# Turning the cross-attention probabilities on TensorE in row tiles of 64 and 48 queries, two heads at a time, in a new order of the slot

## The chip, the cores and the metric

The kernel runs on one core of one Trainium2 chip. The metric is the device time of one execution in microseconds (us); lower is better. Five engines work side by side and are tied together by semaphores: TensorE (PE; its weight loads are PEld in the trace), VectorE (DVE), ScalarE (ACT), GpSimd (POOL) and the queue of SyncE (SP), which here only issues transfers.

## What is computed

One decoder layer in float32 with a layer norm behind each part: self attention (16 heads of 64), cross attention (16 heads of 16 over 375 keys), and a mixture of 8 experts with a shared expert. Only the cross attention is touched by the change, and a corner of the layer norm that stands ahead of it:

```
x: (8, 112, 256)   ctx: (8, 375, 256)   mask: (1, 1, 112, 375)
x = layernorm(x + self_attention(x))
q, k, v = split_heads(x @ Wq.T + bq), split_heads(ctx @ Wk.T + bk), split_heads(ctx @ Wv.T + bv)
scores = einsum('bhqd,bhkd->bhqk', q, k) / sqrt(16)
probs  = softmax(where(mask == 0, -1e10, scores))
out    = einsum('bhqk,bhkd->bhqd', probs, v)
x = layernorm(x + out @ Wo.T + bo)
x = layernorm(x + experts(x) + shared_expert(x))
```

## The kernel before

The program is written by hand, one instruction stream for each engine. Its cross attention is 32 **slots**: slot n = 4 b + g holds batch b and group g of four heads (`STRIPS` = 4), whose 112 queries stand against 375 keys. What a slot does for its four heads:

- `score2(n)` on TensorE (L633): four products with 16 real rows in strips of 32 rows of the array, one strip for each head, into PSUM banks 0 to 3.
- `mask_and_max(n, r)` on VectorE (L1285), once for each head r: adds the mask, writes the probabilities' arguments to SBUF (`p2`) and takes the maximum. When it is done the head's score bank is free (`max2`).
- `exps2(n, r)` on ScalarE (L1038): the exponential in place.
- `turn2_(n, r)` on TensorE (L653): three transposes of 112 queries by 128 keys (the last 120) of one head. The probabilities are the loaded operand, an identity streams against them. Heads 0 and 1 go to banks 4 and 7, heads 2 and 3 to **banks 0 and 1, which are the score banks of heads 0 and 1 of the next slot**: hence the waits for `max2` in it.
- `evac_pt` on ScalarE (L1045, heads 0 to 2) and `evac_pt2` on VectorE (L1293, head 3): the turned probabilities from PSUM to `pT2`.
- `value2(n)` on TensorE (L670): twelve products with the values in column tiles of 32, one for each head.

Work of other slots and batches fills the gaps, at places 0, 1 and 2 of a slot on TensorE and 0 to 4 on VectorE, by hand in the functions `between`: at g = 0 and 1, place 0, the projection of the next batch's keys (`project_k`, L543); at g = 2 and 3, place 0, the turning of the last batch's outputs (`turn_o`, L677, and `turn_on`, L683), which are short; at place 1 of g = 0, 2 and 3 the projection of values (`project_v`, L550); at (3, 2) the output projection (`out2`, L689); at (1, 1) from batch 3 a turning of x (`turn_x2`, L695); for batches 2 and 4 the projection of queries (`project_q`, L535). Two slots are in flight at once: slot n's scores run, slot n-1's probabilities are turned, slot n-2's values are multiplied. TensorE's order in a slot was scores, heads 0 and 1 of n-1 turned, place 0, heads 2 and 3 of n-1 turned, places 1 and 2, values of n-2. Every engine takes its instructions in the order written; only weight loads run ahead of the products.

Slot 0 has one thing more: `out1(NT - 1)` (L521), the last output projection of the self attention, stands at its place 0, and VectorE adds the residual to it (`ln1_a`, L1170, by `add_rest`) at place 3, behind all four maxima.

Of the kernel before, what the change touches and what calls it, by code (L numbers as in the profile page):

```python
# [20 lines left out]
B, S, C = 8, 112, 256  # L21
# [6 lines left out]
KT = 3  # L28
SP = S2 + S2 % 2
KEYS = [(128 * t, min(128 * t + 128, S2)) for t in range(KT)]  # L30
# [24 lines left out]
def build(nc, a, out):  # L55
    ctx = ExitStack()
    with ctx:
# [177 lines left out]
        PE_S1, PE_J1, PE_U1, PE_W1 = bank[0:2], bank[2:4], bank[4:8], bank[7][:, 256:512]  # L235
        U1_ALL = banks[:, 4 * 512:8 * 512].rearrange("p (c n) -> p c n", c=STRIPS)
        PE_S2, PE_V2, PE_M2 = bank[0:STRIPS], bank[5], bank[6]
        PE_T2 = (bank[4], bank[7], PE_S2[0], PE_S2[1])
        PE_L2 = PE_S2[2]

        def block1(j, full=True):
# [182 lines left out]
        def _(pe):  # L424
# [209 lines left out]
                                   start=True, stop=True)  # L634
                mm.then_inc(scores2, 1)

            def turn2_(n, r):
                pe.wait_ge(exp2, n * STRIPS + r + 1)
                if n == 0 and r == 0:
                    pe.wait_ge(ot1[0], B)  # L640
                    pe.wait_ge(ot1[1], B)
                elif n == 0 and r == 1:
                    pe.wait_ge(y1, NT)
                elif r == 0:
                    pe.wait_ge(pt2_act, n * 3 - 2)
                elif r == 1:
                    pe.wait_ge(pt2_act, n * 3 - 1)
                elif n + 1 < SLOTS:
                    pe.wait_ge(max2, (n + 1) * STRIPS + r - 1)
                i = n * STRIPS + r  # L650
                for t in range(KT):
                    k0, k1 = KEYS[t][0], min(KEYS[t][0] + 128, SP)
                    mm = pe.transpose(PE_T2[r][0:k1 - k0, t * S:(t + 1) * S], p2_rows[:, i % RING, k0:k1], ident[0:S, 0:S])  # L653
                mm.then_inc(turn2, 1)

            def value2(n):
# [62 lines left out]
            def between(n, place):  # L719

                b, g = n // GROUPS, n % GROUPS
                if place == 1:
                    pe.wait_ge(max2, n * STRIPS + 3)
                if b == 0:
                    between_first(g, place)
                if (g, place) == (0, 1) and b >= 1:
                    project_v(2, b, PE_L2)
                if (g, place) == (0, 0) and 1 <= b < B - 1:
                    if b == 1:
                        pe.wait_ge(x1t_sb, NT)  # L730
                    elif b == 2:
                        pe.wait_ge(ont_sb, 1)
                    else:
                        pe.wait_ge(y2, b - 2)
                    project_k(0, b + 1)
                if (g, place) == (1, 0) and 1 <= b < B - 1:
                    pe.wait_ge(k_sb, (b + 1) * KC + 1)
                    project_k(1, b + 1)
                if (g, place) == (1, 1) and b >= 3:
                    turn_x2(b - 3)  # L740
                if (g, place) == (1, 2) and b in (2, 4):
                    pe.wait_ge(k_sb, (b + 2) * KC)
                    project_q(b // 2 + 1)
                if (g, place) == (2, 0) and b >= 1:
                    if b in (2, 4):
                        pe.wait_ge(q_sb, b // 2 + 2)
                    elif b + 1 < B:
                        pe.wait_ge(k_sb, (b + 2) * KC)
                    else:
                        pe.wait_ge(y2, B - 3)  # L750
                    turn_o(b - 1)
                if (g, place) == (2, 1) and b + 1 < B:
                    project_v(0, b + 1, PE_L2)
                if (g, place) == (3, 0) and b >= 1:
# [20 lines left out]

            for n in range(SLOTS):
                score2(n)
                if n >= 1:
                    turn2_(n - 1, 0)
                    turn2_(n - 1, 1)  # L780
                between(n, 0)
                if n >= 1:
                    turn2_(n - 1, 2)
                    turn2_(n - 1, 3)
                between(n, 1)
                between(n, 2)
                if n >= 2:
                    value2(n - 2)
            out2(NT - 2)
            turn2_(SLOTS - 1, 0)  # L790
            turn2_(SLOTS - 1, 1)
            value2(SLOTS - 2)
            turn2_(SLOTS - 1, 2)
            turn2_(SLOTS - 1, 3)

            def logits_first():

# [48 lines left out]
            pe.wait_ge(w_loaded["shared"], 32)  # L846
            pe.wait_ge(max2, SLOTS * STRIPS)
            shared(0, 0, range(0, 1))
            value2(SLOTS - 1)
            shared(0, 0, range(1, 2))  # L850
            turn_x2(NT - 2, bank[1])
            pe.wait_ge(y2, NT - 1)
            turn_o(B - 1)
            shared(0, 1, range(0, 1))
            turn_on(B - 1)
            shared(0, 1, range(1, 2))
            logits_first()
            out2(NT - 1)
            shared(1, 0)
# [109 lines left out]
        def _(act):  # L969
# [67 lines left out]
                act.wait_ge(max2, i + 1)  # L1037
                act.activation(p2[i % RING], p2[i % RING], ACT.Exp, bias=nm2[:, i % H:i % H + 1], scale=-1.0).then_inc(exp2, 1)  # L1038

            def evac_pt(n, r):  # L1040
                i = n * STRIPS + r
                act.wait_ge(turn2, i + 1)
                if n >= 2:
                    act.wait_ge(pv2, n - 1)
                act.activation(pT2[:, i % RING], PE_T2[r][:, 0:KT * S].rearrange("p (k n) -> p k n", k=KT),  # L1045
                               ACT.Copy).then_inc(pt2_act, 1)

            def before_exps(n):

                b, g = n // GROUPS, n % GROUPS  # L1050
                if b == 0 and g >= 2:
                    evac_x1(g + 2)
                if g == 1 and 1 <= b < B - 1:
                    evac_k(0, b + 1)

            def between(n, place):

                b, g = n // GROUPS, n % GROUPS
                if (g, place) == (0, 1) and b == 0:
                    evac_x1(2)  # L1060
                if (g, place) == (1, 0) and b == 0:
                    evac_x1(3)
                if (g, place) == (1, 0) and 1 <= b < B - 1:
                    evac_k(1, b + 1)
                if (g, place) == (3, 0) and b == 0:
                    evac_x1(6)
                if (g, place) == (3, 0) and b >= 1:
                    evac_on(b - 1)

            for n in range(SLOTS):  # L1070
                before_exps(n)
                if n >= 1:
                    evac_pt(n - 1, 0)
                exps2(n, 0)
                if n >= 1:
                    evac_pt(n - 1, 1)
                exps2(n, 1)
                between(n, 0)
                if n >= 1:
                    evac_pt(n - 1, 2)  # L1080
                exps2(n, 2)
                between(n, 1)
                exps2(n, 3)
            evac_pt(SLOTS - 1, 0)
            evac_pt(SLOTS - 1, 1)
            evac_pt(SLOTS - 1, 2)
            evac_x2(NT - 2, bank[1])

            def evac_logits():
# [43 lines left out]
        def _(v):  # L1133
# [144 lines left out]
            def mask_and_max(n, r):  # L1278

                i = n * STRIPS + r  # L1280
                v.wait_ge(scores2, n + 1)
                if i >= RING:
                    v.wait_ge(turn2, i - RING + 1)
                v.sem_inc(pause, 1)
                v.tensor_tensor_reduce(p2[i % RING], PE_S2[r][0:S, 0:S2], bias[:], 1.0, 3e38, ALU.add, ALU.min,  # L1285
                                       accum_out=nm2[:, i % H:i % H + 1]).then_inc(max2, 1)

            def evac_pt2(n):
                i = n * STRIPS + STRIPS - 1
                v.wait_ge(turn2, i + 1)  # L1290
                if n >= 2:
                    v.wait_ge(pv2, n - 1)
                v.tensor_copy(pT2[:, i % RING], PE_T2[STRIPS - 1][:, 0:KT * S].rearrange("p (k n) -> p k n", k=KT)).then_inc(pt2_dve, 1)  # L1293

            def evac_ot(b):
                v.wait_ge(pv2, GROUPS * (b + 1))
# [28 lines left out]
            def between(n, place):  # L1325

                b, g = n // GROUPS, n % GROUPS
                if n == 0 and place == 3:
                    ln1_a(NT - 1)
                if n == 1 and place == 1:  # L1330
                    ln1_b(NT - 1)
                if (g, place) == (0, 0) and b >= 3:
# [9 lines left out]
                if (g, place) == (1, 4) and b in (2, 4):  # L1342
                    evac_q(b // 2 + 1)
                if (g, place) == (2, 2) and b == 0:
                    evac_q(1)
# [222 lines left out]
```

## Time and profile before

| | |
|---|---|
| median of 3 runs (lowest, highest) | 428.31 us (427.61, 429.25) |
| the profiled execution | 428.63 us, span 426.9 us |
| busy over the span: PE, PEld, DVE, ACT, POOL | 94%, 67%, 59%, 45%, 12% |
| granted TensorE clock, mean | 0.992 |

The cross attention stands between 160.8 and 321.5 us of the span. A busy share is the time in which at least one instruction ran. A row of the timeline merges neighbouring instructions of one kind and gives their start, the time from the start of the first to the end of the last, and what was waited for.

### The profile page before, as it was taken

How to read it: one execution, taken by the hardware profiler on the slowest of the kernel's cores; microseconds unless marked ns; L12 is line 12 of the kernel's file. 1: busy time of each engine (PE TensorE's matmuls, PEld its weight loads, DVE VectorE, ACT ScalarE, POOL GpSimd, SP SyncE). 2: the span in 40 equal slices, each digit the busy share in tenths (PEclk: the TensorE clock that was granted, in tenths of full speed). 3: DMA queues.
4: the chain of work that ended last, by engine and by line, in shares of the span. 5: the costliest groups of instructions: out<-in, count | busy, mean ns of one | idle time of the engine just before them, and what ended most of it. 6: DMA issues, size and time to landing. Idle time of an engine off the chain costs nothing.

```text
span 426.9 us, 12682 instructions
## 1 busy us (share of the span) xinstructions
PE 402.9 (94%) x4986; PEld 284.7 (67%) x4987; DVE 252.5 (59%) x729; ACT 192.5 (45%) x575; POOL 51.2 (12%) x79
## 2 busy tenths in 40 slices
PE   8989999999999788999999999999899999999992
PEld 7857878878787565666666666666565475566661
DVE  1357775856667555666668676768673642244443
ACT  1054462443616526677667656667683101111220
POOL 4010001101011001000001010100100054222333
PEclk9999999999999999999999999999999999999998
DMA  7998100000000013050404040920000013121210
GB/s 250 381 390 239 33 3 3 2 5 2 4 3 2 4 38 134 16 185 3 185 2 185 9 178 2 374 110 2 0 4 2 2 61 100 62 62 58 71 44 25
DMA packets 15255, 34.48 MB, mean 81 GB/s; under 512 B 2381, under 2 KB 9150, under 8 KB 13920
## 3 DMA queue, kind: packets, MB, share of 16 engines
q1 hardware_dynamic: 13952, 30.72, 20.5%
q0 software_dynamic: 1104, 2.76, 1.8%
q8 instruction: 39, 0.64, 0.6%
q10 hardware_dynamic: 144, 0.23, 0.2%
q14 instruction: 16, 0.13, 0.1%
HBM read 27.27 MB, written 6.70 MB: 80 GB/s over the span
## 4 chain that ended last, share of the span: by engine, by line
PE 47%; issue 38%; DVE 9%; ACT 4%; POOL 2%; POOLq 0%; DVEq 0%; ACTq 0%
PE banks L444 9%; PE banks L830 5%; PE banks L923 4%; PE banks L899 4%; PE banks L905 4%; PE banks L466 4%; PE banks L521 3%; PE banks L486 3%; ACT p L984 3%; PE banks L842 3%; PE banks L508 3%; DVE p L1155 2%; DVE pT L1164 1%; DVE nm L1147 1%; POOL xb L377 1%
## 5 line engine op out<-in xcount | busy, mean ns | idle before, releaser
L1285 DVE CUSTOM_DVE_ANT_0 p<-banks,mask 112x375 f32<-112x375 f32 x128 | 62.6, 542 | 28.2 <-PE banks L633 28.1
L1038 ACT ACTIVATE p<-p,nm 112x375 f32<-112x375 f32 x128 | 73.8, 603 | 5.3 <-DVE nm L1285 5.2
L1045 ACT ACTIVATE pT<-banks 128x336 f32<-128x336 f32 x96 | 42.3, 442 | 42.2 <-PE banks L653 41.9
L653 PEld LDWEIGHTS banks<-ident,p 112*128 112x128 f32 (+1 forms) x384 | 38.4, 140 | 28.9 <-issue 22.0
L984 ACT ACTIVATE p<-banks,nm 128x112 f32<-128x112 f32 x128 | 43.2, 363 | 31.5 <-DVE nm L1147 31.5
L653 PE MATMUL banks<-ident,p 112*128 112x112 f32 (+1 forms) x384 | 53.2, 266 | 1.9 <-DVE nm L1285 1.5
L444 PE MATMUL banks<-x2T,arena 128*128 128x224 f32 x256 | 52.5, 361 | 0.0
L444 PEld LDWEIGHTS banks<-x2T,arena 128*128 128x128 f32 x256 | 48.9, 194 | 1.8 <-ACT arena L974 0.2
L359 POOL TENSOR_TENSOR rstd<-veps,minus_half 128x1 f32<-128x1 f32 x14 | 7.7, 551 | 286.1 <-DVE veps L1179 286.1
L1140 DVE TENSOR_SCALAR arena<-banks 128x448 f32<-128x448 f32 x32 | 19.8, 620 | 28.9 <-PE banks L444 28.9
L466 PE MATMUL banks<-arena,x2T 128*32 128x256 f32 (+1 forms) x512 | 29.9, 381 | 1.7 <-issue 1.4
L633 PE MATMUL banks<-kT,qz 32*112 32x375 f32 x256 | 28.8, 516 | 1.6 <-ACT pT L1045 0.8
L521 PE MATMUL banks<-arena 128*128 128x256 f32 x112 | 27.7, 404 | 0.3 <-ACT arena L991 0.3
L984 ACT ACTIVATION_READ_ACCUMULATOR p<-banks,nm 128x1 f32 x128 | 27.7, 216 | 0.0
L830 PE MATMUL banks<-x2T,ugs 128*128 128x512 f32 (+1 forms) x64 | 26.2, 546 | 0.2 <-DVE pT L1380 0.2
L550 PE MATMUL banks<-wx,mid 128*128 128x256 f32 (+1 forms) x96 | 26.1, 396 | 0.0
L1114 ACT ACTIVATE p<-banks 128x512 f32<-128x512 f32 x9 | 5.4, 597 | 44.8 <-PE banks L899 44.8
L521 PEld LDWEIGHTS banks<-arena 128*128 128x128 f32 x112 | 21.9, 200 | 5.0 <-issue 1.1
L670 PE MATMUL banks<-pT,v 128*32 128x112 f32 (+1 forms) x768 | 25.1, 263 | 0.0
L466 PEld LDWEIGHTS banks<-arena,x2T 128*32 128x32 f32 (+1 forms) x512 | 16.1, 108 | 13.2 <-issue 3.7
L543 PE MATMUL banks<-mid,wx 128*128 128x375 f32 x64 | 23.0, 483 | 1.2 <-DVE qz L1222 1.2
L670 PEld LDWEIGHTS banks<-pT,v 128*32 128x32 f32 (+1 forms) x768 | 17.4, 110 | 9.4 <-issue 5.8
(144 smaller groups left out, 566.8 us busy)
## 6 DMA issues: line engine op xcount, KB each, us to landing
arena<-in_ug SPq DMA_DIRECT2D x8, 1024.0 KB, 5.7
arena<-in_dn SPq DMA_DIRECT2D x8, 512.0 KB, 6.7
mid<-in_ctxT SPq DMA_DIRECT2D x8, 375.0 KB, 3.3
slots_s<-blank SPq DMA_DIRECT2D x14, 128.5 KB
arena<-in_wqk SPq DMA_DIRECT2D x7, 256.0 KB, 6.1
slots_x<-blank SPq DMA_DIRECT2D x14, 128.0 KB
p<-slots_s SPq DMA_DIRECT2D x9, 128.5 KB, 2.0
kT<-slots_x SPq DMA_DIRECT2D x9, 128.0 KB, 2.1
```

The source lines that it names most:

```text
L444: mm = pe.matmul(J[:, m * S_PAIR:(m + 1) * S_PAIR], wqk[:, 2 * u + m, k, :], xT[:, i, k, :], start=(k == 0), stop=(k == KC - 1))
L466: mm = pe.matmul(PE_J1[c][SQ * strip:SQ * strip + m, (j % 2) * 256:(j % 2) * 256 + 256], xT[:, b // 2, k, at:at + m], wv1[:, strip // 2, k ...
L521: mm = pe.matmul(PE_W1[:, 0:C], oT1[:, k, t * TILE:(t + 1) * TILE], wout[:, k, :], start=(k == 0), stop=(k == 7))
L550: mm = pe.matmul(M[0:k1 - k0, 0:C], ctxT[:, b % 2, k, k0:k1], wx[:, 2, k, :], start=(k == 0), stop=(k == KC - 1))
L633: mm = pe.matmul(PE_S2[r][0:S, 0:S2], qz[rows_r, b // 2 % 2, m, par, b % 2, :], kT2[rows_r, b % 2, m, :], start=True, stop=True)
L653: mm = pe.transpose(PE_T2[r][0:k1 - k0, t * S:(t + 1) * S], p2_rows[:, i % RING, k0:k1], ident[0:S, 0:S])
L670: mm = pe.matmul(PE_V2[VP * r:VP * r + VP, g * S:(g + 1) * S], v2[0:n_keys, b % 2, t, g * STRIPS + r, :], pT2[0:n_keys, (n * STRIPS + r) % ...
L830: mm = pe.matmul(bank[2 + 2 * (n % 2) + part][:, 0:width(grp)], ugs[:, k, part * HID + m * 128:part * HID + (m + 1) * 128], x2T[:, k, grp ...
L984: e = act.activation(p1[g][:, i, 0:S], PE_S1[g % 2][:, i * 128:i * 128 + S], ACT.Exp, bias=nm1[:, n:n + 1], accum_out=rs1[:, n:n + 1])
L1038: act.activation(p2[i % RING], p2[i % RING], ACT.Exp, bias=nm2[:, i % H:i % H + 1], scale=-1.0).then_inc(exp2, 1)
L1045: act.activation(pT2[:, i % RING], PE_T2[r][:, 0:KT * S].rearrange("p (k n) -> p k n", k=KT), ACT.Copy).then_inc(pt2_act, 1)
L1285: v.tensor_tensor_reduce(p2[i % RING], PE_S2[r][0:S, 0:S2], bias[:], 1.0, 3e38, ALU.add, ALU.min, accum_out=nm2[:, i % H:i % H + 1]).then_ ...
```

## The change

A head pair is turned at a time, and each transpose is cut in two row tiles of the array: queries 0 to 63 in rows 0 to 63, queries 64 to 111 in rows 64 to 111, each into a bank of its own. So 24 transposes of 64 or 48 columns stand where 12 of 112 stood. Each pair now fills two banks by halves of the queries, and the evacuations go by half: ScalarE copies three pieces (384, 288 and 384 columns), VectorE one (288). TensorE's order in a slot is scores of n, place 0, **second pair of n-1**, places 1 and 2, values of n-2, **first pair of n**. The last slot's pairs move too. The evacuations of keys go one to slot g = 0 and one to g = 1 (both were in g = 1), `project_q` goes from (1, 2) to (2, 0) in batches 2 and 4 and `turn_o` behind it to (2, 2) there, and in slot 0 the residual sum of `ln1_a` goes from place 3 to place 1, ahead of the third maximum, because the first pair of slot 0 now waits for it. The core of the diff:

```diff
-        PE_T2 = (bank[4], bank[7], PE_S2[0], PE_S2[1])
+        PE_T2 = ((bank[4], bank[7]), (PE_S2[0], PE_S2[1]))
+        HALVES = ((0, 64), (64, S))
...
-            def turn2_(n, r):
-                pe.wait_ge(exp2, n * STRIPS + r + 1)
-                if n == 0 and r == 0:
+            def turn2_(n, p):
+
+                pe.wait_ge(exp2, n * STRIPS + 2 * p + 2)
+                if n == 0 and p == 0:
                     pe.wait_ge(ot1[0], B)
                     pe.wait_ge(ot1[1], B)
-                elif n == 0 and r == 1:
                     pe.wait_ge(y1, NT)
-                elif r == 0:
-                    pe.wait_ge(pt2_act, n * 3 - 2)
-                elif r == 1:
-                    pe.wait_ge(pt2_act, n * 3 - 1)
+                elif p == 0:
+                    pe.wait_ge(pt2_act, 3 * n - 1)
                 elif n + 1 < SLOTS:
-                    pe.wait_ge(max2, (n + 1) * STRIPS + r - 1)
-                i = n * STRIPS + r
-                for t in range(KT):
-                    k0, k1 = KEYS[t][0], min(KEYS[t][0] + 128, SP)
-                    mm = pe.transpose(PE_T2[r][0:k1 - k0, t * S:(t + 1) * S], p2_rows[:, i % RING, k0:k1], ident[0:S, 0:S])
+                    pe.wait_ge(max2, (n + 1) * STRIPS + 2)
+                for j in range(2):
+                    i = n * STRIPS + 2 * p + j
+                    for t in range(KT):
+                        k0, k1 = KEYS[t][0], min(KEYS[t][0] + 128, SP)
+                        for half, (q0, q1) in enumerate(HALVES):
+                            at = (j * KT + t) * (q1 - q0)
+                            mm = pe.transpose(PE_T2[p][half][0:k1 - k0, at:at + q1 - q0],
+                                              p2_rows[q0:q1, i % RING, k0:k1], ident[q0:q1, q0:q1])
                 mm.then_inc(turn2, 1)
...
-                if (g, place) == (1, 2) and b in (2, 4):
+                if (g, place) == (2, 0) and b in (2, 4):
                     pe.wait_ge(k_sb, (b + 2) * KC)
                     project_q(b // 2 + 1)
-                if (g, place) == (2, 0) and b >= 1:
+                if (g, place) == (2, 2 if b in (2, 4) else 0) and b >= 1:
...
             for n in range(SLOTS):
                 score2(n)
-                if n >= 1:
-                    turn2_(n - 1, 0)
-                    turn2_(n - 1, 1)
                 between(n, 0)
                 if n >= 1:
-                    turn2_(n - 1, 2)
-                    turn2_(n - 1, 3)
+                    turn2_(n - 1, 1)
                 between(n, 1)
                 between(n, 2)
                 if n >= 2:
                     value2(n - 2)
-            out2(NT - 2)
-            turn2_(SLOTS - 1, 0)
-            turn2_(SLOTS - 1, 1)
+                if n == SLOTS - 1:
+                    out2(NT - 2)
+                turn2_(n, 0)
             value2(SLOTS - 2)
-            turn2_(SLOTS - 1, 2)
-            turn2_(SLOTS - 1, 3)
...
             shared(0, 0, range(0, 1))
+            turn2_(SLOTS - 1, 1)
+            shared(0, 0, range(1, 2))
             value2(SLOTS - 1)
-            shared(0, 0, range(1, 2))
...
-            def evac_pt(n, r):
-                i = n * STRIPS + r
-                act.wait_ge(turn2, i + 1)
+            def evac_pt(n, p, half):
+
+                act.wait_ge(turn2, 2 * n + p + 1)
...
+                if n == 0 and place == 1:
+                    add_rest(PE_W1[:, 0:C], wout1, xb1, NT - 1, (NT - 1) % 2, y1)
                 if n == 0 and place == 3:
-                    ln1_a(NT - 1)
+                    moments(NT - 1, (NT - 1) % 2, y1, st1, ag1, ve1)
```

How TensorE's order moves in slot 11, batch 2, group 3. Names are the written and the read buffers (`banks` is PSUM, `p` the probabilities, `o` the last batch's outputs, `kT` and `qz` keys and queries), then the output's partitions by columns. Before:

```order
L633 MATMUL banks<-kT,qz 112x375 x4
L653 MATMUL banks<-ident,p 128x112 x2
L653 MATMUL banks<-ident,p 120x112
L653 MATMUL banks<-ident,p 128x112 x2
L653 MATMUL banks<-ident,p 120x112
L683 MATMUL banks<-ident,o 128x112 x2
L653 MATMUL banks<-ident,p 128x112 x2
L653 MATMUL banks<-ident,p 120x112
...
L550 MATMUL banks<-wx,mid 128x256 x2
L689 MATMUL banks<-wx,x1T 128x256 x2
L670 MATMUL banks<-pT,v 32x112 x12
L633 MATMUL banks<-kT,qz 112x375 x4
```

And now, in the same slot (L634 are the scores, L655 the transposes, L673 the values):

```order
L634 MATMUL banks<-kT,qz 112x375 x4
L686 MATMUL banks<-ident,o 128x112 x2
L655 MATMUL banks<-ident,p 128x64
L655 MATMUL banks<-ident,p 128x48
...
L551 MATMUL banks<-wx,mid 128x256 x2
L692 MATMUL banks<-wx,x1T 128x256 x2
L673 MATMUL banks<-pT,v 32x112 x12
L655 MATMUL banks<-ident,p 128x64
L655 MATMUL banks<-ident,p 128x48
...
L634 MATMUL banks<-kT,qz 112x375 x4
```

The six transposes of the first pair stood between the scores and `turn_on`; twelve half transposes of the next slot's first pair now stand between the values and the next scores, and only `turn_on` is left between the scores and the second pair.

On VectorE in slot 0, before: four maxima (each a pair of rows), then the residual sum and its moments.

```order
L1285 ISA p,nm<-banks,mask 112x375
L1285 ISA nm 112x1
...
L1170 TENSOR_TENSOR ybuf<-banks,xb 128x256
L1174 BN_STATS stats<-ybuf 128x6
```

And now (L1280 is the maximum, L1165 the sum):

```order
L1280 ISA p,nm<-banks,mask 112x375
L1280 ISA nm 112x1
L1280 ISA p,nm<-banks,mask 112x375
L1280 ISA nm 112x1
L1165 TENSOR_TENSOR ybuf<-banks,xb 128x256
L1280 ISA p,nm<-banks,mask 112x375
L1280 ISA nm 112x1
L1280 ISA p,nm<-banks,mask 112x375
L1280 ISA nm 112x1
L1169 BN_STATS stats<-ybuf 128x6
```

The sum, which reads the result of `out1(NT - 1)`, now stands ahead of the maxima of heads 2 and 3.

## Rows read from the trace of the kernel before

**Rows 1.** Stretch: length; busy us of PE, PEld, DVE, ACT, POOL; clock; DMA
```profile
160.76:321.54 160.78, 155.35 (x1647) 104.50 (x1643) 110.97 (x374) 111.28 (x250) 8.58 (x14) 1.00 0.25 92
```
**Rows 2.** Timeline of slot 11 (b 2, g 3): start, us, engine, line
```profile
214.50 0.90 PE L633 MATMUL banks<-kT,qz 32*112 32x375 f32 x8
215.33 0.80 PE L653 MATMUL banks<-ident,p 112*128 112x112 f32 x6
215.65 0.55 DVE L1285 CUSTOM_DVE_ANT_0 p<-banks,mask 112x375 f32<-112x375 f32 x1 [0.78 <-PE banks L633]
215.97 0.35 PE L683 MATMUL banks<-ident,o 112*128 112x112 f32 x2
216.35 0.95 PE L653 MATMUL banks<-ident,p 112*128 112x112 f32 x6
216.59 0.08 DVE L1285 DVE_READ_ACCUMULATOR2_ANT nm<- 112x1 f32 x1
216.79 0.29 PEld L653 LDWEIGHTS banks<-ident,p 112*128 112x128 f32 x3 [0.18 <-issue]
217.19 1.13 PE L550 MATMUL banks<-wx,mid 128*128 128x256 f32 x4
218.16 1.03 PE L689 MATMUL banks<-wx,x1T 128*128 128x256 f32 x4
219.12 0.79 PE L670 MATMUL banks<-pT,v 128*32 128x112 f32 x24
219.83 0.90 PE L633 MATMUL banks<-kT,qz 32*112 32x375 f32 x8
```
**Rows 3.** Transposes L653, all 384: duration ns min/median/max
```profile
L653 PE MATMUL banks<-ident,p x384: 257/259/320, 166.7 to 321.4; 112*128 112x112 f32 x128, 112*120 112x112 f32 x64
```
**Rows 4.** Timeline, second pair behind project_k in slot 12, and project_q
```profile
222.58 0.74 PE L653 MATMUL banks<-ident,p 112*128 112x112 f32 x6
...
171.53 1.69 PE L535 MATMUL banks<-x1T,wx 128*128 128x224 f32 x8
```
**Rows 5.** Timeline, scores of slots 13, 14, 15; DVE's late maximum in slot 13
```profile
224.91 0.90 PE L633 MATMUL banks<-kT,qz 32*112 32x375 f32 x8
229.86 0.90 PE L633 MATMUL banks<-kT,qz 32*112 32x375 f32 x8 [0.27 <-ACT pT L1045]
234.41 0.90 PE L633 MATMUL banks<-kT,qz 32*112 32x375 f32 x8
...
226.91 0.54 DVE L1285 CUSTOM_DVE_ANT_0 p<-banks,mask 112x375 f32<-112x375 f32 x1
```
**Rows 6.** Timeline, scores of slots 4, 8, 16, 20, 28, 31; last out2
```profile
180.49 0.90 PE L633 MATMUL banks<-kT,qz 32*112 32x375 f32 x8
198.74 0.90 PE L633 MATMUL banks<-kT,qz 32*112 32x375 f32 x8
239.74 0.90 PE L633 MATMUL banks<-kT,qz 32*112 32x375 f32 x8
262.01 0.90 PE L633 MATMUL banks<-kT,qz 32*112 32x375 f32 x8
301.84 0.90 PE L633 MATMUL banks<-kT,qz 32*112 32x375 f32 x8
314.96 0.90 PE L633 MATMUL banks<-kT,qz 32*112 32x375 f32 x8
328.02 1.13 PE L689 MATMUL banks<-wx,x1T 128*128 128x256 f32 x4
```
**Rows 7.** Timeline of slot 0 and the scores of slot 1
```profile
160.76 0.90 PE L633 MATMUL banks<-kT,qz 32*112 32x375 f32 x8
165.51 0.38 PE L528 MATMUL banks<-ident,xres 128*128 128x128 f32 x2
165.72 0.42 DVE L1170 TENSOR_TENSOR ybuf<-banks,xb 128x256 f32<-128x256 f32 x1 [1.86 <-PE banks L521]
165.83 0.90 PE L633 MATMUL banks<-kT,qz 32*112 32x375 f32 x8
```

More of the change, by code:

```diff
@@ L848, in _ @@
             shared(0, 0, range(0, 1))
+            turn2_(SLOTS - 1, 1)
+            shared(0, 0, range(1, 2))
             value2(SLOTS - 1)
-            shared(0, 0, range(1, 2))
             turn_x2(NT - 2, bank[1])
+            shared(0, 1, range(0, 1))
             pe.wait_ge(y2, NT - 1)
             turn_o(B - 1)
-            shared(0, 1, range(0, 1))
+            shared(0, 1, range(1, 2))
             turn_on(B - 1)
-            shared(0, 1, range(1, 2))
             logits_first()
@@ L1038, in exps2 @@
                 act.activation(p2[i % RING], p2[i % RING], ACT.Exp, bias=nm2[:, i % H:i % H + 1], scale=-1.0).then_inc(exp2, 1)
-            def evac_pt(n, r):
-                i = n * STRIPS + r
-                act.wait_ge(turn2, i + 1)
+            def evac_pt(n, p, half):
+                act.wait_ge(turn2, 2 * n + p + 1)
                 if n >= 2:
                     act.wait_ge(pv2, n - 1)
-                act.activation(pT2[:, i % RING], PE_T2[r][:, 0:KT * S].rearrange("p (k n) -> p k n", k=KT),
+                i, (q0, q1) = (n * STRIPS + 2 * p) % RING, HALVES[half]
+                act.activation(pT2[:, i:i + 2, :, q0:q1],
+                               PE_T2[p][half][:, 0:2 * KT * (q1 - q0)].rearrange("p (r t n) -> p r t n", r=2, t=KT),
                                ACT.Copy).then_inc(pt2_act, 1)
[L1048 to L1054, printed above, removed]
             def between(n, place):
@@ L1062, in between @@
                     evac_x1(3)
-                if (g, place) == (1, 0) and 1 <= b < B - 1:
-                    evac_k(1, b + 1)
+                if (g, place) == (1, 2) and b == 0:
+                    evac_x1(4)
+                if (g, place) == (2, 2) and b == 0:
+                    evac_x1(5)
                 if (g, place) == (3, 0) and b == 0:
                     evac_x1(6)
+                if (g, place) in ((0, 0), (1, 0)) and 1 <= b < B - 1:
+                    evac_k(g, b + 1)
                 if (g, place) == (3, 0) and b >= 1:
@@ L1070, in _ @@
             for n in range(SLOTS):
-                before_exps(n)
                 if n >= 1:
-                    evac_pt(n - 1, 0)
+                    evac_pt(n - 1, 0, 0)
+                    evac_pt(n - 1, 0, 1)
                 exps2(n, 0)
-                if n >= 1:
-                    evac_pt(n - 1, 1)
                 exps2(n, 1)
@@ L1079, in _ @@
                 if n >= 1:
-                    evac_pt(n - 1, 2)
+                    evac_pt(n - 1, 1, 0)
                 exps2(n, 2)
@@ L1083, in _ @@
                 exps2(n, 3)
-            evac_pt(SLOTS - 1, 0)
-            evac_pt(SLOTS - 1, 1)
-            evac_pt(SLOTS - 1, 2)
+                between(n, 2)
+            evac_pt(SLOTS - 1, 0, 0)
+            evac_pt(SLOTS - 1, 0, 1)
+            evac_pt(SLOTS - 1, 1, 0)
             evac_x2(NT - 2, bank[1])
@@ L1282, in mask_and_max @@
                 if i >= RING:
-                    v.wait_ge(turn2, i - RING + 1)
+                    v.wait_ge(turn2, 2 * (n - 2) + r // 2 + 1)
                 v.sem_inc(pause, 1)
@@ L1288, in evac_pt2 @@
             def evac_pt2(n):
-                i = n * STRIPS + STRIPS - 1
-                v.wait_ge(turn2, i + 1)
+                v.wait_ge(turn2, 2 * n + 2)
                 if n >= 2:
                     v.wait_ge(pv2, n - 1)
-                v.tensor_copy(pT2[:, i % RING], PE_T2[STRIPS - 1][:, 0:KT * S].rearrange("p (k n) -> p k n", k=KT)).then_inc(pt2_dve, 1)
+                i, (q0, q1) = (n * STRIPS + 2) % RING, HALVES[1]
+                v.tensor_copy(pT2[:, i:i + 2, :, q0:q1],
+                              PE_T2[1][1][:, 0:2 * KT * (q1 - q0)].rearrange("p (r t n) -> p r t n", r=2, t=KT)).then_inc(pt2_dve, 1)
             def evac_ot(b):
@@ L1341, in between @@
                     ln2_b(b - 3)
-                if (g, place) == (1, 4) and b in (2, 4):
+                if (g, place) == (2, 2) and b in (0, 2, 4):
                     evac_q(b // 2 + 1)
-                if (g, place) == (2, 2) and b == 0:
-                    evac_q(1)
                 if (g, place) == (2, 0) and b >= 1:
```

## The prediction

> **What bounds the kernel now.** First the busy time by stretch: in the 160.8 us of the cross attention TensorE (PE) is busy 155.4 us, VectorE 111, ScalarE 111, at a granted clock of 1.00 [rows 1]. That looks like a TensorE bound. A busy TensorE hides waits of under a quarter of a microsecond, though (a product's 0.26 us of duration is mostly pipeline), so next I read one slot in the timeline [rows 2]. The slot begins with its scores at 214.50. VectorE starts the first maximum 1.15 us later and takes 0.47 for each; the second one's last part (the accumulator read, 216.59 + 0.08) ends at 216.67, and the weights of head 3's transposes load at 216.79. So **nothing that overwrites both borrowed score banks can start before slot start + 2.29 us**, however fast TensorE is. In this slot TensorE reached that point with its work done; the 0.64 us in which heads 0 and 1 were turned (215.33 to 215.97) cost nothing, since they lay in the 1.15 + 0.94 us that VectorE needs anyway. In slots with a key projection at place 0 TensorE arrives later, at 2.75 (222.58 against 219.83) [rows 2, 4], and there it is the bound.
>
> Lengths before: g = 3 with `out2` 5.33 us [rows 2], g = 2 4.55, g = 1 of batch 3 4.95, g = 0 5.08 [rows 2, 5].
>
> **What a half-transposed pair costs.** Six transposes in a row take 0.74 us from first start to last end [rows 4], one lasts 0.259 [rows 3]: (0.74 - 0.26)/5 = 0.096 us each for 112 columns, 0.86 ns a column. If the two row tiles run at the same time, twelve halves are six steps of 64 x 0.86 = 0.055 us. That they do is how the scores behave: eight instructions of 375 columns in four row tiles take 0.90 us, where eight in a row would take 8 x 375 x 0.86 = 2.6 us; and the issue keeps up, since the values' 24 instructions start (0.79 - 0.26)/23 = 23 ns apart [rows 2], under the 27.5 needed here. So streaming falls from 6 x 0.096 = 0.58 to 0.33 us.
>
> To that comes what a change of tile shape costs. Scores stream 2 x 375 x 0.86 = 0.64 us, the step to the next kind takes 0.83; values stream 6 x 0.096 = 0.58, the step is 0.71 (219.12 to 219.83) [rows 2]: 0.13 to 0.19 us. In both the next kind starts 0.07 us ahead of the recorded end. Built the same way, a pair is 0.06 (weights not loaded ahead; 0.80 instead of 0.74 [rows 2, 4]) + 11 x 0.0275 + (0.259 - 48 x 0.00086) - 0.07 = **0.51, taken as 0.50 us**. Not measured here; bounds: 0.38 if a switch costs next to nothing beyond the streaming, 0.83 if the two row tiles take turns (twelve steps).
>
> The Trainium skill (TensorEngine Tiling (Array Packing), Key Properties) says that changing the tiling mode, not just the tile, drains TensorE, and that different tiles load weights and multiply in parallel. The slot had three such changes (scores to transposes, fillers to values, values to scores) and gets six. Without the drain in the sum a pair would cost its 0.33 of streaming and the forecast would be 63 x 0.17 = 10.7 us lower, a clear gain; the 0.13 to 0.19 us at the steps above agree with the rule, so I keep them.
>
> **The change in the slot.** The second pair starts at 2.29 (place 0 lies ahead of it: the longest, a key projection, took 2.75 - 0.83 - 0.64 = 1.28 and now pays 0.13 for a switch, 0.83 + 1.41 = 2.24) and ends at 2.79. Then come the fillers: one value projection 1.06 (1.13 less 0.07), or 0.97 with `out2`'s 0.96 behind it, the values 0.72, and the **first pair, 0.50, which now has nothing over it**: VectorE's clock for the next slot starts only when the next scores do, and these stand behind it.
> - g = 0: 2.79 + 1.06 + 0.72 + 0.50 = 5.07 (was 5.08: what the halves save, the pinned start takes back).
> - g = 2: 5.07 (was 4.55). g = 3: 2.79 + 0.97 + 0.96 + 0.72 + 0.50 = 5.94 (was 5.33); in batch 1, without `out2`, 5.07.
> - g = 1: 2.79 + 0.72 + 0.50 = 4.01 in batches 1 and 2. From batch 3 VectorE is late there, as now (first maximum at 226.91, 2.00 after the scores instead of 1.15 [rows 5]), for it hangs on the last layer norm's tail, which starts behind the value projection of g = 0. That starts at 2.79 instead of 3.32 in its slot, so VectorE is late by 0.36 only, and the slot is 2.65 + 0.50 + 0.37 (`turn_x2`: 2 x 128 x 0.86 = 0.22 and a switch) + 0.72 + 0.50 = 4.74 (was 4.95).
> - g = 2 of batches 2 and 4: `project_q` (1.69 - 0.07 = 1.62 [rows 4]) moves under VectorE's wait, the pair starts at 2.47, then 0.50 + 0.97 + 0.54 (`turn_o`, 4 x 128 x 0.86 and 0.10) + 0.72 + 0.50 = 5.7. This is the real gain.
>
> By batch, before from [rows 2, 5, 6]: batch 1 18.25 to 5.07 + 4.01 + 5.07 + 5.07 = 19.22 (+1.0); batch 2 21.09 to 20.74 (-0.35); batch 3 19.91 to 20.82 (+0.9); batch 4 22.27 to 21.47 (-0.8); batches 5 and 6 39.83 to 41.64 (+1.8); the first three slots of batch 7, 13.12, to 5.07 + 4.74 + 4.01 = 13.82 (+0.7). From slot 31 to the last `out2` (13.06 us [rows 6]) the same work stands in another order with the same waits: 0, with 0.5 either way.
>
> **Slot 0.** The residual sum waits for `out1` and starts at 165.72, ends at 166.14 [rows 7]. Now it stands ahead of maxima 2 and 3, so these run from 166.14 to 167.16 instead of under `out1`. The turning of x at (0, 2) waits for the third (166.7, was 165.51), then comes the new first pair, and slot 1's scores start at 166.8 + 0.37 + 0.50 = 167.67 (was 165.83 [rows 7]): +1.8. Slots 1 to 3 took 14.66 us; I get 4.2 + 5.8 + 5.07 = 15.1 (+0.4), the 5.8 with `project_q` waiting for a turned tile of x that ScalarE now copies behind its four exponentials.
>
> ScalarE copies 1056 columns a slot instead of 1008 and has 49 us free in 161 [rows 1]; one key evacuation a slot instead of two in g = 1 evens it out: 0. VectorE's piece gets smaller: 0, its chain of maxima is what counts.
>
> **Sum.** +1.8 + 0.4 + 1.0 - 0.35 + 0.9 - 0.8 + 1.8 + 0.7 = +5.4 us. Against the profiled execution's 428.63 this is 434.0; that run lies 0.3 over the median, so 433.7 on the median's scale.
>
> **The rivals.**
> - *The pairs are cheap.* All 63 pairs behind slot 0's maxima lie on the path, so each 0.01 us of a pair is 0.63 us. At 0.416 the sum is zero; at the lower bound 0.38 it is 5.4 - 7.6 = -2.2: 426.1. For: the weights might load ahead across the switch, as they do within a kind. Against: in [rows 2] the transposes' span behind the scores is 0.80, not 0.74. This is the mechanism that decides the sign. Below 0.38, by some better order that I don't see, 8%; between 0.38 and 0.45, 15%.
> - *The row tiles take turns.* The 128 columns loaded are the same for a half as for a whole, and transposes in row tiles stand nowhere in this trace. Twelve steps of 0.055: +0.33 x 63 = 20.8 us more, 454. Against: the scores. 7%.
> - *TensorE stays the bound* and the change does what its half streaming says: the start at 2.29 would have to give way, say by VectorE starting earlier. Each pair 0.60 to 0.50, 6.3 us less: 422. It can't, as long as the wait for the second maximum stands in the program: 2%.
> - *The clock falls.* TensorE would wait 0.9 to 1.5 us in most slots. Before, it stood at 1.00 over the whole stretch, with waits of the same kind but shorter [rows 1]. At 1.2 instead of 2.4 GHz for a tenth of the stretch, some 16 us: 450. 2%.
>
> **How the numbers follow.** A measurement of this kernel can tell about 0.5%, 2.1 us. The forecast with a pair from 0.45 to 0.60, 430.5 to 440, has 66%; a pair from 0.38 to 0.45, 426 to 430.5, mostly "same", 15%; a pair under 0.38 or a TensorE bound 10%; row tiles in turn or a lower clock 9%. The range 427.5 to 440 leaves out, below, the 10% and the end of the cheap pairs, and above, the 9%. Faster 0.11, same 0.16, slower 0.73.
>
> **What would show it.** Right: the second pair's weights load 2.3 us after its slot's scores in nearly every slot, with "PE waits for DVE nm" as a new long row of the waits (about 0.9 us in g = 2, 1.1 in g = 3); slot lengths 5.1, 4.7, 5.1, 5.9; both pairs with a span of about 0.57; slot 1 at 167.7. Wrong: pair spans of 0.45 or less, or of 0.8; scores following the first pair with a gap for ScalarE's exponentials of the same slot (the first pair of n needs them in n), which I take to be ready 1 us before; a second pair that waits less than 2.2 us.

## The result and the profile after

| | median | lowest to highest |
|---|---|---|
| the kernel before | 428.07 us | 427.61 to 429.25, 4 runs |
| the changed kernel | 435.75 us | 433.38 to 438.93, 4 runs |

The ratio is 1.018, 95% interval 1.0098 to 1.0262: 7.7 us slower, where 433.7 us and +5.4 were forecast. The changed kernel's four times lie in two pairs: 433.4 and 433.8 us at a mean granted clock of 0.993, 437.7 and 438.9 at 0.986 and 0.982. The profiled execution is one of the first pair (433.83 us, span 432.1).

The busy times over the same work, from slot 0's scores to the last `out2`, of the changed kernel (columns as in [rows 1]):

```profile
157.71:332.72 175.01, 154.66 (x2086) 99.14 (x2083) 110.72 (x379) 116.11 (x253) 8.73 (x14) 0.99 0.23 85
```

Before, this stretch took 328.02 - 160.76 = 167.26 us [rows 6, 7]: it is 7.75 us longer. The span grew by 5.2 only: slot 0 began 3.05 us earlier, and what follows the last `out2` took 0.5 longer. Ahead of slot 0, 1.7 us were won in the first 45 us, while weights arrive, 1.7 where the kernel before ran one `out1` of the self attention at the lower clock level (5.41 us instead of 3.72, behind a wait of 3.03 us) and this execution did not, and 0.3 were lost again. None of that belongs to the change: the same lead differs from execution to execution, and slot 0 of this same program began at 160.56 us in another (experiment 5).

The timeline of slot 11 of the changed kernel, TensorE's rows, against [rows 2] (the x12 rows count both halves, under the form of the first):

```profile
213.47 0.90 PE L634 MATMUL banks<-kT,qz 32*112 32x375 f32 x8
214.30 0.41 PE L686 MATMUL banks<-ident,o 112*128 112x112 f32 x2
215.79 0.57 PE L655 MATMUL banks<-ident,p 64*128 64x64 f32 x12 [1.08 <-DVE nm L1280]
216.29 1.13 PE L551 MATMUL banks<-wx,mid 128*128 128x256 f32 x4
217.26 1.03 PE L692 MATMUL banks<-wx,x1T 128*128 128x256 f32 x4
218.22 0.78 PE L673 MATMUL banks<-pT,v 128*32 128x112 f32 x24
218.93 0.58 PE L655 MATMUL banks<-ident,p 64*128 64x64 f32 x12
219.44 0.90 PE L634 MATMUL banks<-kT,qz 32*112 32x375 f32 x8
```

The slot is 5.97 us long (5.33 before). TensorE waits 1.08 us for `nm`, VectorE's maximum, and all that follows the second pair is held up with it; the pair starts 2.32 us after the scores; and the first pair costs a step of 0.51 us (218.93 to 219.44) that is new at this place. The waits say it for the whole stretch (who waits for whom: us in total, how often, the longest; `issue` is idle time that no other engine caused in the profile).

```profile
PEld banks L655 <- issue: 32.5, 50, 2.4
ACT p L1036 <- DVE nm L1280: 31.7, 36, 3.0
ACT pT L1044 <- PE banks L655: 22.7, 27, 1.6
PE banks L655 <- DVE nm L1280: 17.5, 19, 1.8
```

TensorE waits 17.5 us in 19 places for a maximum, where the kernel before had 1.5 us in 3 places. Behind a key or query projection the wait is gone, or 0.36 to 0.70 us where VectorE is late in g = 1. Elsewhere it is 0.84 us in g = 2 and 1.08 in g = 3, and 1.43 and 1.82 at the start of batch 7. That is the order's signature: TensorE has less to do ahead of the maximum and stands longer.

### The profile page after: what moved, and what is told of

Its sections match the earlier page's. It is cut to its first block, busy times and chain, and to the rows that moved or that the text cites. A ratio compares the mean times of both kernels' runs of the same rounds, so it can differ in the third digit from the quotient of the medians.

```text
span 432.1 us, 13388 instructions
## 1 busy us (share of the span) xinstructions
PE 394.1 (91%) x5370; PEld 274.8 (64%) x5371; DVE 250.3 (58%) x729; ACT 195.6 (45%) x575; POOL 50.8 (12%) x79
## 4 chain that ended last, share of the span: by engine, by line
PE 46%; issue 39%; DVE 9%; ACT 3%; POOL 2%; POOLq 0%; DVEq 0%; ACTq 0%
PE banks L445 9%; PE banks L827 5%; PE banks L467 4%; PE banks L921 4%; PE banks L897 4%; PE banks L903 3%; DVE p L1150 3%; PE banks L839 3%; PE banks L487 3%; PE banks L509 2%; ACT p L982 2%; PE banks L522 2%; DVE pT L1159 1%; DVE nm L1142 1%; POOL xb L378 1%
## 5 line engine op out<-in xcount | busy, mean ns | idle before, releaser
L1280 DVE CUSTOM_DVE_ANT_0 p<-banks,mask 112x375 f32<-112x375 f32 x128 | 62.9, 542 | 40.8 <-PE banks L634 40.8
L1036 ACT ACTIVATE p<-p,nm 112x375 f32<-112x375 f32 x128 | 71.1, 600 | 31.7 <-DVE nm L1280 31.7
L655 PE MATMUL banks<-ident,p 48*128 48x48 f32 (+3 forms) x768 | 37.0, 229 | 18.7 <-DVE nm L1280 17.5
L655 PEld LDWEIGHTS banks<-ident,p 48*128 48x128 f32 (+3 forms) x768 | 29.5, 138 | 36.7 <-issue 32.5
L1044 ACT ACTIVATE pT<-banks 128x384 f32<-128x384 f32 (+1 forms) x96 | 40.6, 458 | 23.2 <-PE banks L655 22.7
L634 PE MATMUL banks<-kT,qz 32*112 32x375 f32 x256 | 29.5, 531 | 0.0
L522 PE MATMUL banks<-arena 128*128 128x256 f32 x112 | 26.0, 386 | 0.3 <-ACT arena L989 0.3
L544 PE MATMUL banks<-mid,wx 128*128 128x375 f32 x64 | 24.1, 500 | 1.4 <-DVE qz L1217 1.4
L673 PE MATMUL banks<-pT,v 128*32 128x112 f32 (+1 forms) x768 | 25.2, 264 | 0.0
L522 PEld LDWEIGHTS banks<-arena 128*128 128x128 f32 x112 | 20.7, 190 | 4.5 <-issue 1.1
L989 ACT ACTIVATE arena<-banks 128x448 f32<-128x448 f32 x16 | 7.8, 541 | 34.4 <-PE banks L509 34.4
```

Source lines behind the costliest of these rows:

```text
L522: mm = pe.matmul(PE_W1[:, 0:C], oT1[:, k, t * TILE:(t + 1) * TILE], wout[:, k, :], start=(k == 0), stop=(k == 7))
L634: mm = pe.matmul(PE_S2[r][0:S, 0:S2], qz[rows_r, b // 2 % 2, m, par, b % 2, :], kT2[rows_r, b % 2, m, :], start=True, stop=True)
L655: mm = pe.transpose(PE_T2[p][half][0:k1 - k0, at:at + q1 - q0], p2_rows[q0:q1, i % RING, k0:k1], ident[q0:q1, q0:q1])
L673: mm = pe.matmul(PE_V2[VP * r:VP * r + VP, g * S:(g + 1) * S], v2[0:n_keys, b % 2, t, g * STRIPS + r, :], pT2[0:n_keys, (n * STRIPS + r) % ...
L1044: act.activation(pT2[:, i:i + 2, :, q0:q1], PE_T2[p][half][:, 0:2 * KT * (q1 - q0)].rearrange("p (r t n) -> p r t n", r=2, t=KT), ACT.Copy ...
```

## The experiments

All eight were run in two groups, each on a chip of its own and with its own runs of the kernel before: 426.76 us (13 runs) beside experiments 1 to 4 and 427.19 us (13 runs) beside 5 to 8. Each ratio is to the kernel before of the same group. Slot lengths are from start of scores to start of scores.

**1. Halves in the old order.** The first pair goes back behind the scores, the residual sum back to place 3:

```diff
                 score2(n)
+                if n >= 1:
+                    turn2_(n - 1, 0)
                 between(n, 0)
...
-                turn2_(n, 0)
```

> The half transposes by pairs stay, but the first pair of n-1 goes back between the scores of n and place 0, under VectorE's first two maxima; the residual sum of slot 0 goes back to place 3. Theory (the order costs, not the halves): a pair of 0.50 us there costs what is 0.64 now in the kernel before, g = 2 slots 4.6 us, g = 3 5.4, g = 0 5.0, batches 2 and 4 gain by project_q: about 428 us, the time of before within 1%. Rival (the halves cost, through twice the switches of tile shape): stays at 432 or more. Rival (the lower clock is the loss): as the theory, and no slot with a wait above 1 us.

429.16 us (10 runs, 428.16 to 431.83), ratio 1.0058 (1.0033 to 1.0084). The timeline of slot 11:

```profile
214.91 0.90 PE L634 MATMUL banks<-kT,qz 32*112 32x375 f32 x8
215.74 0.57 PE L655 MATMUL banks<-ident,p 64*128 64x64 f32 x12
216.24 0.41 PE L686 MATMUL banks<-ident,o 112*128 112x112 f32 x2
217.22 0.57 PE L655 MATMUL banks<-ident,p 64*128 64x64 f32 x12 [0.57 <-DVE nm L1281]
217.72 1.13 PE L551 MATMUL banks<-wx,mid 128*128 128x256 f32 x4
```

The pair costs the same 0.50 us but the wait shrinks from 1.08 to 0.57: it lies under the maxima, and the slot is 5.45 instead of 5.97. In g = 2 4.67 instead of 5.10. So the order is most of the loss.

The slots are still a little longer than in the kernel before, 4.67 and 5.45 for 4.55 and 5.33. The whole 0.12 us of slot 11 lies at the second pair: the value projection behind it starts 2.81 us after the scores, 2.69 before [rows 2], and every step after that is as long as it was to 0.01. Before, head 2 waited for the first maximum only and head 3 for the second, so head 2's three transposes ran early (216.35) and only head 3's stood behind the second maximum (weights at 216.79); a pair waits for both. So this 0.12 is the price of turning by pairs, not of the halves. What the halves cost their neighbours shows in slot 12, where nothing waits:

```profile
221.70 1.53 PE L544 MATMUL banks<-mid,wx 128*128 128x375 f32 x4
223.16 0.58 PE L655 MATMUL banks<-ident,p 64*128 64x64 f32 x12
223.66 1.12 PE L551 MATMUL banks<-wx,mid 128*119 128x256 f32 x4
```

The key projection takes a step of 1.46 us (1.28 before) and the value projection 1.06 (0.97 before); the two pairs give 0.20 of it back, and the slot is 5.14 us instead of 5.08. Batches 2 and 4 win by `project_q`. The profiled execution also lost 2.6 us in slot 2 (8.56 us against 5.94 before), with a granted clock of 0.79 from 165 to 170 us and 0.53 from 170 to 175, and 1.3 in slots 29 and 30 (0.66 from 310 to 315 us). So such falls come in this order too.

**2. The new order with whole transposes.** Twelve transposes of 112 queries a slot, by pairs, everything else as in the changed kernel:

```diff
-                        for half, (q0, q1) in enumerate(HALVES):
-                            at = (j * KT + t) * (q1 - q0)
-                            mm = pe.transpose(PE_T2[p][half][0:k1 - k0, at:at + q1 - q0],
-                                              p2_rows[q0:q1, i % RING, k0:k1], ident[q0:q1, q0:q1])
+                        mm = pe.transpose(PE_T2[p][j][0:k1 - k0, t * S:(t + 1) * S], p2_rows[:, i % RING, k0:k1], ident[0:S, 0:S])
```

> The new order with whole transposes of 112 queries, still by pairs: the order alone. Theory: a pair's step goes from 0.50 to about 0.68 us, both pairs on the path in nearly every slot, 63 x 0.18 = 11 us more than the changed kernel in the same clock: 444 us. Rival (the halves are what costs, by the switches): faster than the changed kernel, 430 or less.

441.87 us (4 runs, 440.97 to 443.06), ratio 1.0345 (1.0298 to 1.0393). The timeline of slot 14 from its second pair on, up to the scores of slot 15:

```profile
236.65 0.77 PE L653 MATMUL banks<-ident,p 112*128 112x112 f32 x6 [0.85 <-DVE nm L1276]
237.26 1.04 PE L551 MATMUL banks<-wx,mid 128*128 128x256 f32 x4
238.23 0.79 PE L670 MATMUL banks<-pT,v 128*32 128x112 f32 x24
238.94 0.80 PE L653 MATMUL banks<-ident,p 112*128 112x112 f32 x6
239.67 0.90 PE L634 MATMUL banks<-kT,qz 32*112 32x375 f32 x8
```

The first pair's step is 0.73 us (238.94 to 239.67) against 0.51 in halves, and the slot is 0.24 longer than the changed kernel's. So halving saves 0.22 us at the first pair. Of the second pair's gain next to nothing is left: its step is 0.61 against 0.50, and 0.09 of that comes back, because a value projection behind whole transposes takes 0.97 and behind halves 1.06. Its weights load 0.10 us ahead of its first product here (237.16 and 237.26) and only together with it behind halves (both at 216.29 in the changed kernel). That missed the expectation: 11 us over the changed kernel, with 0.18 for both pairs, and by the ratios it is 5.6 (1.0345 against 1.0215 in experiment 5).

**3. Unread products under the waits.** The changed kernel with two products that nobody reads where TensorE waits, all over before the maximum it waits for:

```diff
+            def idle_products(n, w):
+                for k in range(n):
+                    pe.matmul(PE_M2[:, 0:w], wx[:, 1, k, 0:128], wx[:, 2:4].rearrange("p j k n -> p (j k n)")[:, 0:w], start=True, stop=True)
...
+                if (g, place) in ((0, 0), (1, 0)) and b == B - 1:
+                    pe.wait_ge(y2, b - 2)
+                    idle_products(2, S2)
...
+                    pe.wait_ge(on_sb, b)
+                    idle_products(2, 256)
                     turn_on(b - 1)
```

> The changed kernel with products that nobody reads, put where TensorE waits for the maxima (0.9 us in g = 2 and 3, 1.4 us in g = 0 and 1 of batch 7), all ending before the 2.29 us mark. Theory (part of the loss and all of the spread between runs is the clock falling to its lower level in those waits): granted clock 1.00 through the cross attention, the fall near 314 us gone, slot lengths 5.1/4.8/5.1/5.9 unchanged, 432 to 433 us in every run. Rival (clock plays no part in the median): 435.7 as the changed kernel, with the same spread of 433 to 439.

434.50 us (4 runs, 432.81 to 436.53), ratio 1.0167 (1.0118 to 1.0215). The slot lengths are those of the changed kernel, and batch 7's first three slots take 13.97 us instead of 15.10: the fall near 314 us is gone. But 432 to 433 us in every run was not met: in the profiled execution the clock fell near 170 us instead (slot 2 6.98 instead of 5.57), where slots 0 and 1 had been left as they were. The interval of four runs still reaches over the changed kernel's 1.0215.

**4. Values ahead of the second pair, in every slot**, in the kernel of experiment 1 (against which this cut is shown):

```diff
                 between(n, 0)
+                if n >= 2:
+                    value2(n - 2)
                 if n >= 1:
                     turn2_(n - 1, 1)
                 between(n, 1)
                 between(n, 2)
-                if n >= 2:
-                    value2(n - 2)
```

> As the kernel with the old order and halves, with the values of n-2 moved ahead of the second pair, so that they too lie under VectorE's maxima. Theory (the slot is pinned by the second maximum at 2.29 us, what counts is how much work stands ahead of it): g = 2 slots 4.15 us, g = 3 4.85, about 421 us. Rival (ScalarE's evacuations or the chain through them bind once TensorE's wait is filled): 425 to 428, with waits of TensorE for the copies of the turned probabilities.

435.83 us (4 runs, 435.71 to 436.49), ratio 1.0216 (1.0171 to 1.0261): 15 us over the 421 expected, and 8 over its rival's 428. Only g = 3 came as expected, 4.83 us. Elsewhere the next scores wait, here those of slot 13:

```profile
229.44 0.90 PE L634 MATMUL banks<-kT,qz 32*112 32x375 f32 x8 [0.72 <-DVE v L1226]
```

A value projection goes to bank 2, which the next scores overwrite. The values' 0.72 us had stood between the two and covered VectorE's copy out of it. Moved ahead, they leave the copy bare: 0.72 us in most slots of g = 0 and 2 (5.87 and 5.00 us, where 5.14 and 4.67 stood with halves in the old order), and behind `turn_x2` in g = 1. In g = 3 of batches 2 to 6 `out2` stands in between, and there the move pays. I had seen the wait for borrowed banks only at the second pair, not at the scores.

**5. The changed kernel again**, as yardstick for the next two.

> The changed kernel itself, as the yardstick of this group. Theory (order and switches cost about 7 us, the rest of the median is the clock, which falls in a part of the executions): 432 to 438 us, the higher ones at a lower mean granted clock; beside the kernel before a ratio of 1.016 to 1.020.

436.31 us (6 runs, 434.66 to 437.94), ratio 1.0215 (1.0184 to 1.0245), a granted clock between 0.979 and 0.986; the ratio lies just over the 1.016 to 1.020 expected. The profiled execution has both falls, slot 2 7.01 us and the first three slots of batch 7 15.29.

**6. More unread products**, also behind `out1` in slot 0 and ahead of the turning of x in slot 1:

```diff
+                if n == 0 and place == 0:
+                    idle_products(1, S2)
...
+                if n == 1 and place == 0:
+                    pe.wait_ge(x1t_sb, 3)
+                    idle_products(1, S2)
```

> As the kernel with unread products under TensorE's waits, with two more places: behind out1 in slot 0 and ahead of the turning of x in slot 1, whose waits (1.0, 1.0 and 0.3 us in 4 us) stood ahead of the fall near 170 us. Theory: the granted clock stays 1.00 from 157 us to the end of the cross attention in the profiled run, the median falls 1 to 3 us under that of the changed kernel in the same group, 432 to 433, with a narrower spread. Rival (the clock is not tied to these waits): same median and spread as the changed kernel.

433.47 us (5 runs, **433.37 to 433.63**), ratio 1.0154 (1.0126 to 1.0181). All five runs lie within 0.26 us, under every one of the six of the changed kernel. Windows of 157 to 180 and 302 to 325 us, first of the changed kernel again (experiment 5), then of this one:

```profile
157.00:180.00 23.00, 20.04 (x286) 13.42 (x286) 10.14 (x36) 12.17 (x27) 1.94 (x3) 0.93 0.20 70
302.00:325.00 23.00, 17.97 (x286) 11.58 (x276) 14.36 (x50) 14.32 (x32) 1.25 (x2) 0.93 0.01 1
```

```profile
157.00:180.00 23.00, 20.63 (x330) 14.34 (x332) 12.50 (x44) 14.92 (x33) 1.94 (x3) 1.00 0.21 71
302.00:325.00 23.00, 22.25 (x316) 14.92 (x320) 15.28 (x54) 15.85 (x35) 1.25 (x2) 1.00 0.01 2
```

The last number but two is the granted clock: 0.93 becomes 1.00 in both. With more work on TensorE the median is 2.8 us lower. The profiled executions say where: outside the two falls (slots 1, 2, 29 and 30) the slots agree within 0.02 us, and from slot 0's scores to the end experiment 5 takes 275.6 us and this one 272.8, 2.8 less. (The other 1.7 us between them lie ahead of slot 0, at 160.56 and 158.89, where both run the same work.) So the products gain what they gain by keeping the clock up.

The narrow spread is more than they can explain. Nothing of theirs stands ahead of slot 0, and that lead alone differed by 2.85 us between the two profiled executions of the changed kernel. Why all five runs are alike there too is not shown; it may be luck.

**7. Slot 0 taken back.**

```diff
                 score2(n)
+                if n == 1:
+                    turn2_(0, 0)
...
-                turn2_(n, 0)
+                if n >= 1:
+                    turn2_(n, 0)
```

> The changed kernel with only slot 0 taken back: its residual sum at place 3 again, its first pair behind the scores of slot 1. Theory (VectorE's sum blocks maxima 2 and 3 until out1 is done): slot 0 5.07 us instead of 6.77, slot 1 within 0.2 of 4.04, so 1.7 us under the changed kernel. Rival (the wait only moves on into slot 1 or 2): slot 1 or 2 longer by as much, no change.

434.50 us (6 runs, 433.52 to 437.19), ratio 1.0192 (1.0158 to 1.0226). Slot 0 is 5.07 instead of 6.77 us, slot 1 4.65 instead of 4.17 (experiment 5), slot 2 6.93 instead of 7.01: the four slots of batch 0 21.75 against 23.05. So 1.3 us of the 1.7 are kept, and 0.4 to 0.5 go on into slot 1, as the rival said for the whole; slot 1 within 0.2 of 4.04 was not met. By the medians it is 1.8, with intervals that overlap; the slots are the better measure.

**8. Whole transposes, old order, three moves.** The kernel before with `project_q` in (2, 0), one key evacuation a slot, and the values ahead of the second pair where experiment 4 showed that it pays:

```diff
+                early = n % GROUPS == 3 and 2 <= n // GROUPS < B - 1
+                if early:
+                    value2(n - 2)
                 if n >= 1:
                     turn2_(n - 1, 2)
                     turn2_(n - 1, 3)
                 between(n, 1)
                 between(n, 2)
-                if n >= 2:
+                if n >= 2 and not early:
                     value2(n - 2)
```

> The kernel before with whole transposes in its own order, and three moves: project_q to (2, 0) in batches 2 and 4, one key evacuation a slot, and in g = 3 of batches 2 to 6 the values of n-2 ahead of the second pair. Theory (what pays is work put under the 2.29 us, no halves needed): g = 3 of these batches 4.8 us instead of 5.33, batches 2 and 4 another 0.7 each, together 3 to 4.5 us under the kernel before: 422.5 to 424 beside 426.8. Rival (the waits for the borrowed banks take it back, as with the values first everywhere): 426 or more.

423.92 us (8 runs, 421.94 to 425.68), ratio 0.9922 (0.9894 to 0.9950): 3.3 us under the kernel before. Slot 11, timeline:

```profile
213.24 0.90 PE L633 MATMUL banks<-kT,qz 32*112 32x375 f32 x8
214.07 0.80 PE L653 MATMUL banks<-ident,p 112*128 112x112 f32 x6
214.71 0.35 PE L683 MATMUL banks<-ident,o 112*128 112x112 f32 x2
214.99 0.78 PE L670 MATMUL banks<-pT,v 128*32 128x112 f32 x24
215.71 0.80 PE L653 MATMUL banks<-ident,p 112*128 112x112 f32 x6
216.34 1.04 PE L550 MATMUL banks<-wx,mid 128*128 128x256 f32 x4
217.22 1.03 PE L689 MATMUL banks<-wx,x1T 128*128 128x256 f32 x4
218.17 0.90 PE L633 MATMUL banks<-kT,qz 32*112 32x375 f32 x8
```

Nothing waits: scores, first pair, `turn_on` and values fill the slot up to 2.47 us, and the slot takes 4.93 us. Batches 2 to 6 take 20.07, 19.52, 21.25, 19.50 and 19.52 us, before 21.09, 19.91, 22.27 and 39.83 for the last two [rows 5, 6]. Five g = 3 slots give 0.40 us each, the two moved projections 0.62 each: 3.2 us, the whole of the difference.

## Why the prediction was right, point by point

**The mark at 2.29 us.** Right, at 2.32 (213.47 to 215.79). Shown by experiment 1: the same pair of the same cost, moved under the maxima, takes 0.43 us (g = 2) and 0.52 (g = 3) out of the slot. The pair starts at 2.32 or 2.33 in nearly every slot of the changed kernel, later only behind `project_q` (2.54) and where VectorE is late in g = 1 (2.72, in batch 4 3.06), and at 3.04 in slot 30, where the clock was low.

**The price of a pair, 0.50 us.** Right: span 0.57 and 0.58, step 0.49 to 0.51. The row tiles run at the same time (in turn it would have been 0.83), and the switch of tile shape costs what was read off two other switches. The instructions' own durations are the same for both row tiles (count, then busy and mean ns):

```profile
L655 PE MATMUL banks<-ident,p 64*128 64x64 f32 x256 | 32.7, 233 | 18.7 <-DVE nm L1280 17.5 <-ACT p L1036 1.2
L655 PE MATMUL banks<-ident,p 48*128 48x48 f32 x256 | 32.6, 233 | 0.0
```

**The slots** (us, forecast and measured in the changed kernel):

| | before | forecast | after |
|---|---|---|---|
| g = 0 | 5.08 | 5.07 | 5.10 |
| g = 1, batches 1 and 2 | 4.13 in batch 1 | 4.01 | 4.06, 4.05 |
| g = 1, batches 3, 5, 6 | 4.95 | 4.74 | 4.82, 4.82, 4.81 |
| g = 2 | 4.55 | 5.07 | 5.10 |
| g = 2 with `project_q` | 4.56 (in g = 1 then) | 5.7 | 5.78 |
| g = 3 with `out2` | 5.33 | 5.94 | 5.97 |
| slot 0 | 5.07 | 6.9 | 6.77 |

Each is right within 0.15, all but slot 0 a little low, 0.03 to 0.08 a slot, since the second pair starts that much later than forecast: at 2.32 instead of 2.29, at 2.72 instead of 2.65 in g = 1, at 2.54 instead of 2.47 behind `project_q`. Over 31 slots this is about 1 us. One slot was missed, g = 1 of batch 4, 5.15 us for 4.74, where the layer norm's tail held VectorE longer than in the other batches (a wait of 0.70 us instead of 0.37).

**Slot 0.** The mechanism was right (experiment 7); +1.8 was forecast for it and +1.7 measured, and taking slot 0 back saves 1.3 of it. Slots 1 to 3 were put at 15.1 and took 14.7: `project_q` follows slot 2's scores at once (169.35, 0.83 us behind them), so the wait for a turned tile of x that was counted there did not come.

**The sum.** At a full clock the stretch takes 173.97 us in experiment 6 against 167.26: +6.7, where +5.4 was forecast. The second pair's later start adds about 1.1 and batch 4 0.6 (22.03 us, 21.47 forecast); slots 0 to 3 came 0.45 under. Experiment 6's median lies 6.3 us over the kernel before. That the comparison's quicker pair (433.4 and 433.8 us) meets the forecast 433.7 is luck: in the profiled one of them the stretch cost 7.75 us instead of 5.4, and the 3.05 us won ahead of slot 0 covered it.

**The rest was the clock.** The sum had no term for it, and the rival that held it was wrong in size. It stood as a rival at 2% and 16 us, one long stretch at the lower level. It came as short falls instead: one within the cross attention in the profiled execution of the comparison, two in that of experiment 5. The first, timeline of slots 28 to 30:

```profile
306.77 0.57 PE L655 MATMUL banks<-ident,p 64*128 64x64 f32 x12 [1.43 <-DVE nm L1280]
...
312.26 0.57 PE L655 MATMUL banks<-ident,p 64*128 64x64 f32 x12 [1.82 <-DVE nm L1280]
...
313.94 0.90 PE L655 MATMUL banks<-ident,p 64*128 64x64 f32 x12
314.77 1.61 PE L634 MATMUL banks<-kT,qz 32*112 32x375 f32 x8
316.31 1.01 PE L680 MATMUL banks<-ident,oT 128*112 128x128 f32 x4
```

After waits of 1.43 and 1.82 us, twelve half transposes take 0.90 us instead of 0.58 and the scores 1.61 instead of 0.90: the lower of the two levels, 1.2 GHz for 2.4, for some 3 us. Batch 7's first three slots cost 15.10 us, in experiment 6 13.98: **1.1 us for this fall**, and 1.3 in experiment 5. The one near 170 us costs 1.6 (slots 1 and 2 take 11.18 us in experiment 5, 9.61 in 6). Both are missing in experiment 6, and it is 2.8 us quicker than experiment 5. So of the 9.1 us between the changed kernel and the one before in that group, 2.8 are clock, 1.3 slot 0, and about 5 the first pair's new place less what the halves and `project_q` give. This takes the kernel before as free of falls in the cross attention, as its one profiled execution is; its other runs were not profiled. That the spread of single runs comes from how many falls an execution has is not shown: in the comparison and in experiments 3 and 7 the longer runs have the lower granted clock, but in experiment 5 the shortest run (434.66 us) has the second lowest (0.982).

**What stays open.** Why the clock falls in one execution and not in the next, with the same waits, no run here tells. How often it falls in the kernel before isn't known either, nor how much of the spread is the lead ahead of slot 0. Why batch 4's layer norm is later than the others' was not followed.

## What to carry to other kernels

An engine that is 97% busy may still not be the bound: find in one period of the timeline the earliest moment at which the next round can start, whatever the engine does, and count only the work behind that moment. Making an instruction cheaper and moving it from ahead of such a mark to behind it loses the whole of its new price; the reverse, moving unchanged work ahead of it, gave 3.3 us here. Binding two heads to one wait moves the first of them behind the mark as well: 0.12 us a slot here. Before moving work, ask also what it was covering: the values had covered the evacuation of a bank that the next scores need.

## What was not expected of the hardware

- The granted clock fell to its lower level behind several short waits, none above 1.82 us (slots 28 and 29). With unread products in those waits the profiled execution kept it at 1.00 there (experiments 5 and 6), and the median fell by 2.8 us.
- Halving a transpose's stream by row tiles saves 0.22 us of 0.73 a pair where other tile shapes stand on both sides of it. Where the neighbours have the whole transposes' shape, they pay for it: a key projection between two pairs 0.18 us and a value projection behind one 0.09, more than the 0.20 that the two pairs save (slot 12, experiment 1 and the kernel before). The key projection's weights load 0.10 us ahead of its first product before (221.20 and 221.30), and only with it between halves (221.69 and 221.70). This agrees with the rule of the Trainium skill (TensorEngine Tiling (Array Packing), Key Properties) that a change of tiling mode drains TensorE.
